# A convolution-sequence layer on one core: x in two scaled f16 halves, with the inverse scale in the softmax weights, in place of three bf16 parts

## What was changed

x is scaled for each token by a power of two and kept as two f16 halves in `xp`. ScalarE squares each token (with a sum) at j = 0 and writes the high half at j = 2, each as four instructions of 512 columns; VectorE makes the scale and its inverse in five small instructions at j = 1, and the low half at j = 3. `e_parts` makes a second set of weights, `ep2`, from the exponentials times the inverse scale; the sums with the masks go on using `ep`. The subtraction into `yz` (`x_rest`), `x_part2` and `x_part3` are gone, and the waits that `x_rest` had for `yz` stand in `add_attention`. In the set-up the squares of `b1` move behind `exp_scores(0)`.

```diff
-        xp = sb("xp", [P, NP, NT, D], bf16)
+        xp = sb("xp", [P, 2, NT, D], f16)
...
# ScalarE
-            def x_part2(n):
-                act.wait_ge(d1_ready, n + 1)
+            def x_squares(n, slot):
+                act.wait_ge(dma_x[slot], x_loaded(n, slot))
                 if not isinstance(n, int) or n > 0:
                     act.wait_ge(xbar_done, n)
+                    act.wait_ge(x_scale_ready, n)
                 if not isinstance(n, int) or n > 1:
                     act.wait_ge(dma_oT, 32 * (n - 1))
-                act.activation(xp[:, 1], yz[:, :, :], ACT.Copy).then_inc(x2_ready, 1)
+                for t in range(NT):
+                    act.activation(xp[:, 1, t].bitcast(bf16), xb[:, slot, t], ACT.Square,
+                                   accum_out=xsq[:, t:t + 1]).then_inc(x_squared, 1)
+
+            def x_high(n, slot):
+                act.wait_ge(x_scale_ready, n + 1)
+                for t in range(NT):
+                    act.activation(xp[:, 0, t], xb[:, slot, t], ACT.Copy, scale=xsc[:, t:t + 1]).then_inc(xhi_ready, 1)
...
-            evacuate_xT(range(0, 2))
-            x_part2(0)
-            evacuate_xT(range(2, NC))
+            x_squares(0, 0)
+            evacuate_xT(range(NC))
...
+                    if j == 0:
+                        x_squares(b + 1, 1 - slot)
                     if j == 2:
-                        x_part2(b + 1)
+                        x_high(b + 1, 1 - slot)
                         exp_scores(b + 1)
# VectorE
-            def x_rest(n, slot):
...
-                dve.tensor_tensor(yz[:, :, :], xb[:, slot], x_top[:, slot, :, 1::2], ALU.subtract).then_inc(d1_ready, 1)
-
-            def x_part3(n):
...
-                dve.tensor_tensor(xp[:, 2], yz[:, :, :], xp[:, 1], ALU.subtract).then_inc(x3_ready, 1)
+            def x_scale(n):
...
+            def x_low(n, slot, ts):
+                dve.wait_ge(x_scale_ready, n + 1)
+                for t in ts:
+                    dve.wait_ge(xhi_ready, NT * n + t + 1)
+                    dve.scalar_tensor_tensor(xp[:, 1, t], xb[:, slot, t], xsc[:, t:t + 1], xp[:, 0, t],
+                                             ALU.mult, ALU.subtract).then_inc(xlo_ready, 1)
 
             def e_parts(n):
...
+                dve.tensor_tensor(e2[:, :, :], ee[:, :, :], xisc[:, :].unsqueeze(2).broadcast_to([P, NT, NH]),
+                                  ALU.mult).then_inc(e2_split, 1)
                 dve.tensor_tensor(ee[:, :, :], ee[:, :, :], ep[:, :, 0], ALU.subtract).then_inc(e_split, 1)
+                dve.tensor_copy(ep2[:, :, 0], e2[:, :, :]).then_inc(e2_split, 1)
...
+                dve.tensor_tensor(e2[:, :, :], e2[:, :, :], ep2[:, :, 0], ALU.subtract).then_inc(e2_split, 1)
...
+                dve.tensor_copy(ep2[:, :, 1], e2[:, :, :]).then_inc(e2_split, 1)
...
+                dve.tensor_tensor(ep2[:, :, 2], e2[:, :, :], ep2[:, :, 1], ALU.subtract).then_inc(e2_split, 1)
# TensorE, weighted_x
                 te.wait_ge(e_split, 3 * (n + 1))
+                te.wait_ge(e2_split, 5 * (n + 1))
...
-                        for g in range(NP):
-                            w = (NP - g) * NH
-                            part = xp[:, g, t, c * P:(c + 1) * P] if g else x_top[:, slot, t, 2 * c * P + 1:2 * (c + 1) * P:2]
-                            te.matmul(aux[0][:, c * W:c * W + w], part,
-                                      ep[:, t, 0:NP - g].rearrange("p g h -> p (g h)"),
-                                      start=(t == 0 and g == 0), stop=(t == NT - 1 and g == NP - 1))
+                        for a in range(2):
+                            w = (NP - a) * NH
+                            te.matmul(aux[0][:, c * W:c * W + w], xp[:, a, t, c * P:(c + 1) * P],
+                                      ep2[:, t, 0:NP - a].rearrange("p g h -> p (g h)"),
+                                      start=(t == 0 and a == 0), stop=(t == NT - 1 and a == 1))
```

More of the change, by code:

```diff
@@ L81, in conv_seq_kernel @@
         ep = sb("ep", [P, NT, NP, NH], bf16)
+        e2 = sb("e2", [P, NT, NH])
+        ep2 = sb("ep2", [P, NT, NP, NH], bf16)
+        xsq = sb("xsq", [P, NT])
+        xpw = sb("xpw", [P, NT])
+        xsc = sb("xsc", [P, NT])
+        xisc = sb("xisc", [P, NT])
         rmx = sb("rmx", [P, NH])
@@ L114, in conv_seq_kernel @@
             "p (q c n) -> p q c n", q=4, c=NC)
-        x_top = xb[:, :, :, :].rearrange("p s t f -> p s (t f)").bitcast(bf16).rearrange("p s (t f) -> p s t f", t=NT)
         xT1_st = xb[:, 0]
@@ L132, in conv_seq_kernel @@
         oT_slot1 = oT[:, 1].rearrange("p a t c k -> p (a t c k)").bitcast(f32).rearrange("p (j n) -> p j n", j=NC)
-        gz = [xp[:, a].rearrange("p t f -> p (t f)").bitcast(f16) for a in range(2)]
+        gz = [xp[:, a].rearrange("p t f -> p (t f)") for a in range(2)]
         w2_st = [y2[:, :, :], oT_slot1, o1b[:, 1], o1b[:, 0]]
@@ L170, in conv_seq_kernel @@
         w1hi_ready, w1lo_ready, w2hi_ready, w2lo_ready = sem("w1hi_ready"), sem("w1lo_ready"), sem("w2hi_ready"), sem("w2lo_ready")
-        d1_ready, x2_ready, x3_ready = sem("d1_ready"), sem("x2_ready"), sem("x3_ready")
+        x_squared, x_scale_step, x_scale_ready = sem("x_squared"), sem("x_scale_step"), sem("x_scale_ready")
+        xhi_ready, xlo_ready, e2_split = sem("xhi_ready"), sem("xlo_ready"), sem("e2_split")
         ffn1_done, ffn2_done, last_acc_done = sem("ffn1_done"), sem("ffn2_done"), sem("last_acc_done")
@@ L396, in high_w2 @@
                                scale=sc[:, 3:4]).then_inc(w2hi_ready, 1)
-            evacuate_xT(range(0, 2))
-            x_part2(0)
-            evacuate_xT(range(2, NC))
+            x_squares(0, 0)
+            evacuate_xT(range(NC))
             act.wait_ge(dma_wqT, 16)
             act.activation(squares, wqT_st, ACT.Square, accum_out=bnd[:, 4:5]).then_inc(wq_squares, 1)
-            act.wait_ge(dma_small, 16)
-            act.activation(b1S[:, :], cols[:, 0:NJ], ACT.Square, scale=2.0 ** 0.5, accum_out=sqp[:, 4:5]).then_inc(b1_squares, 1)
+            x_high(0, 0)
             act.wait_ge(wq_scale, 1)
@@ L407, in _ @@
             exp_scores(0)
+            act.wait_ge(dma_small, 16)
+            act.activation(b1S[:, :], cols[:, 0:NJ], ACT.Square, scale=2.0 ** 0.5, accum_out=sqp[:, 4:5]).then_inc(b1_squares, 1)
             squares_w1(0)
@@ L499, in scores_shift @@
                                   ALU.subtract).then_inc(rs_ready, 1)
-            def x_rest(n, slot):
[L503 to L507, removed]
-                if not isinstance(n, int) or n > 0:
-                    dve.wait_ge(o1b_ready, n)
-                dve.tensor_tensor(yz[:, :, :], xb[:, slot], x_top[:, slot, :, 1::2], ALU.subtract).then_inc(d1_ready, 1)
@@ L512, in x_part3 @@
-            def x_part3(n):
[L513 to L516, removed]
-                dve.tensor_tensor(xp[:, 2], yz[:, :, :], xp[:, 1], ALU.subtract).then_inc(x3_ready, 1)
+            def x_scale(n):
+                k = 4 * n
+                dve.wait_ge(x_squared, NT * (n + 1))
+                if not isinstance(n, int) or n > 0:
+                    dve.wait_ge(xhi_ready, NT * n)
+                    dve.wait_ge(xlo_ready, NT * n)
+                dve.tensor_scalar(xsq[:, :], xsq[:, :], 1e-36, None, ALU.max).then_inc(x_scale_step, 1)
+                dve.wait_ge(x_scale_step, k + 1)
+                dve.tensor_scalar(xpw[:, :].bitcast(u32), xsq[:, :].bitcast(u32), 1, 0x7F800000,
+                                  ALU.logical_shift_right, ALU.bitwise_and).then_inc(x_scale_step, 1)
+                dve.wait_ge(x_scale_step, k + 2)
+                dve.tensor_scalar(xsc[:, :].bitcast(u32), xpw[:, :].bitcast(u32), 0x7F800000, None,
+                                  ALU.bitwise_xor).then_inc(x_scale_step, 1)
+                dve.tensor_scalar(xisc[:, :], xpw[:, :], 2.0 ** 50, None, ALU.mult).then_inc(x_scale_step, 1)
+                dve.wait_ge(x_scale_step, k + 4)
+                dve.tensor_scalar(xsc[:, :], xsc[:, :], 2.0 ** -51, None, ALU.mult).then_inc(x_scale_ready, 1)
@@ L521, in e_parts @@
                 dve.wait_ge(e1_ready, n + 1)
+                dve.wait_ge(x_scale_step, 4 * n + 4)
+                dve.tensor_tensor(e2[:, :, :], ee[:, :, :], xisc[:, :].unsqueeze(2).broadcast_to([P, NT, NH]),
+                                  ALU.mult).then_inc(e2_split, 1)
+                dve.wait_ge(e2_split, 5 * n + 1)
                 dve.tensor_tensor(ee[:, :, :], ee[:, :, :], ep[:, :, 0], ALU.subtract).then_inc(e_split, 1)
+                dve.tensor_copy(ep2[:, :, 0], e2[:, :, :]).then_inc(e2_split, 1)
                 dve.wait_ge(e_split, 3 * n + 1)
                 dve.tensor_copy(ep[:, :, 1], ee[:, :, :]).then_inc(e_split, 1)
+                dve.wait_ge(e2_split, 5 * n + 2)
+                dve.tensor_tensor(e2[:, :, :], e2[:, :, :], ep2[:, :, 0], ALU.subtract).then_inc(e2_split, 1)
                 dve.wait_ge(e_split, 3 * n + 2)
```

(27 more changed lines are left out.)

## The program it belongs to

```python
q = x @ Wq.T + _pe(S, D)[:, None, None, :]
q5 = jnp.swapaxes(q.reshape(H, Wd, S, NH, depth), 2, 3)
k_t = jnp.swapaxes(q5, 3, 4)
bmm_qk = jnp.einsum('hwink,hwijm->hwinm', q5 * scale, k_t)
qk = jax.nn.softmax(bmm_qk, axis=-1)
qk = jnp.einsum('hwink,hwijm->hwinm', qk, k_t)
attn_weights = jax.nn.softmax(qk, axis=-1)
out = jnp.einsum('hwijk,hwikn->hwijn', attn_weights, q5)
attn_out = out.reshape(S, H, Wd, NH * depth) @ Wfc.T
o1 = _ln(x + attn_out, g1, be1)
ffn = jax.nn.relu(o1 @ W1.T + b1) @ W2.T + b2
return _ln(o1 + ffn, g2, be2)
```

## The kernel as it stood

| what | value |
|---|---|
| median of 3 runs (lowest, highest) | 1431.52 us (1429.85, 1432.53) |
| the profiled execution: its own time, its span | 1432.18 us, 1430.4 us |
| granted TensorE clock, mean of the span | 0.993 of full speed |
| VectorE busy | 1010.4 us, 71% of the span, 2178 instructions |
| ScalarE busy | 476.0 us, 33% of the span, 622 instructions |
| GpSimd busy | 70.1 us, 5% of the span |
| DMA | 65.35 MB moved, mean 46 GB/s |

### One profiled run, no edit

One profiled execution on the slowest core, in us unless ns is written; L12 is line 12 of the kernel. 1 busy time (PEld: TensorE's weight loads), 2 busy tenths in 40 slices (PEclk: granted clock), 3 DMA queues, 4 the chain that ended last, 5 costly groups with the idle time before them and its releaser, 6 DMA issues.

```text
span 1430.4 us, 21095 instructions
## 1 busy us (share of the span) xinstructions
PE 1412.5 (99%) x7879; PEld 674.9 (47%) x7879; DVE 1010.4 (71%) x2178; ACT 476.0 (33%) x622; POOL 70.1 (5%) x93
## 2 busy tenths in 40 slices
PE   7999999999999999999999999999999999999998
PEld 6544444444444444444444444444444444444443
DVE  5888786777767777786777767777786777854524
ACT  5653333233332323333233332323333233332322
POOL 0100000000000000000000000000000000000001
PEclk8999999999999999999999999999999999999999
DMA  9302010120201102011110201102011110100100
GB/s 353 112 1 62 30 46 17 63 30 30 63 1 63 30 30 62 31 39 25 63 30 30 62 2 63 30 30 62 24 40 30 62 30 30 30 1 30 30 30 30
DMA packets 76809, 65.35 MB, mean 46 GB/s; under 512 B 64160, under 2 KB 65952, under 8 KB 72736
## 3 DMA queue, kind: packets, MB, share of 16 engines
q1 hardware_dynamic: 76272, 63.71, 15.2%
q10 hardware_dynamic: 432, 0.27, 0.1%
HBM read 31.47 MB, written 16.78 MB: 34 GB/s over the span
## 4 chain that ended last, share of the span: by engine, by line
PE 97%; DVE 1%; ACT 1%; DMA 0%; POOL 0%; issue 0%; POOLq 0%; DVEq 0%
PE hps L919 46%; PE acc L943 15%; PE acc L948 15%; PE acc L944 15%; PE aux L861 1%; PE aux L892 1%; PE aux L882 1%; PE hps L982 1%; DMA masks_sb<-in_masks 0%; PE aux L976 0%; PE acc L969 0%; PE aux L866 0%; POOL var_eps L304 0%; DVE y L831 0%; DVE bn L823 0%
## 5 line engine op out<-in xcount | busy, mean ns | idle before, releaser
L919 PE MATMUL hps<-oT,w1hi 128*128 128x512 f16 x2040 | 606.8, 379 | 0.0
L344 ACT ACTIVATE hhi<-hps,b1S,cc 128x512 f16<-128x512 f32 x250 | 194.2, 777 | 859.8 <-PE hps L919 859.7
L610 DVE TENSOR_TENSOR hlo<-hf,hhi 128x512 f16<-128x512 f32 x250 | 172.8, 692 | 311.3 <-ACT hf L348 310.9
L919 PE MATMUL hps<-oT,w1lo 128*128 128x512 f16 x1020 | 386.6, 379 | 0.0
L944 PE MATMUL acc<-w,hhi 128*128 128x512 f16 x996 | 377.4, 379 | 0.0
L943 PE MATMUL acc<-w,hhi 128*128 128x512 f16 x996 | 377.3, 379 | 0.0
L919 PEld LDWEIGHTS hps<-oT,w1hi 128*128 128x128 f16 x2040 | 199.7, 98 | 241.0 <-issue 0.6
L481 DVE SCALAR_TENSOR_TENSOR scr<-xb,wrB 128x512 f32<-128x512 f32 x448 | 286.7, 687 | 0.0
L948 PE MATMUL acc<-w,hlo 128*128 128x512 f16 x996 | 255.6, 379 | 0.0
L348 ACT ACTIVATE hf<-hps,b1S,cc 128x512 f32<-128x512 f32 x250 | 192.0, 768 | 0.0
L919 PEld LDWEIGHTS hps<-oT,w1lo 128*128 128x128 f16 x1020 | 99.8, 98 | 120.3
(11 more groups left out here) (165 smaller groups left out, 798.1 us busy)
## 6 DMA issues: line engine op xcount, KB each, us to landing
xb<-in_x SPq DMA_DIRECT2D x16, 1024.0 KB, 5.3
out_y<-y SPq DMA_DIRECT2D x15, 1024.0 KB, 3.9
w<-in_w1T SPq DMA_DIRECT2D x4, 1024.0 KB, 14.2
y<-in_w2T SPq DMA_DIRECT2D x2, 1024.0 KB, 9.6
o1b<-in_w2T SPq DMA_DIRECT2D x2, 1024.0 KB, 16.3
peb<-in_pe_parts SPq DMA_DIRECT2D x48, 32.0 KB, 4.5
w1lo<-in_wqT SPq DMA_DIRECT2D x1, 1024.0 KB, 8.3
w1lo<-in_wfc SPq DMA_DIRECT2D x1, 1024.0 KB, 10.5
```

The source lines that it names most:

```text
L344: act.activation(hhi[:, s], hps[s][:, :], ACT.Relu, bias=b1S[:, j:j + 1], scale=c1).then_inc(hhi_ready, 1)
L610: dve.tensor_tensor(hlo[:, s], hf[:, s], hhi[:, s], ALU.subtract).then_inc(hlo_ready, 1)
L919: mm = te.matmul(hps[s][:, :].rearrange("p (t k) -> p t k", t=NT), w[:, c, cols_], oT[:, slot, o, :, c], start=(k == 0), stop=(k == 3 * NC ...
```

## A guess before measuring

The prediction took TensorE, busy 99% of the span, to bound the kernel. 1431.5 us less 6.3 us for the small matmuls plus 0.3 us for one more wait gave 1425.5 us, range 1421.5 to 1428.5 us.

## On the chip

Change in run time: -0.4%.

| what | before | after |
|---|---|---|
| median of 5 runs (lowest, highest) | 1431.52 us (1428.54, 1432.53) | 1424.62 us (1424.58, 1425.49) |
| the profiled execution: its own time, its span | 1432.18 us, 1430.4 us | 1424.60 us, 1422.4 us |
| granted TensorE clock, mean of the span | 0.993 | 0.996 |
| VectorE busy | 1010.4 us, 71% | 1001.6 us, 70% |
| ScalarE busy | 476.0 us, 33% | 525.4 us, 37% |

What follows compares the result with a forecast made beforehand.

Steps and rivals of the forecast that it cites:

- main step: Weighted sum on TensorE: 32 small matmuls instead of 48 in each block, 6.3 us off over 16 blocks.
- A matmul costs 24.6 ns, and 16 of them 0.39 us a block: Weighted sum: 1.18 us for 48 matmuls; the remaining ones, with 24 or 16 columns, taken at the same 24.6 ns.
- A few hundredths of a microsecond a block for one more wait: Ahead of the remaining small matmuls: one more wait may give back at most 0.5 us in all; 0.3 us counted.
- VectorE and ScalarE stay out of the chain: Split and low half end near 508, TensorE takes them at 511.44: 3 us of slack; ScalarE's added work fits its gaps.
- Nothing for the set-up: Set-up: longer split ends near 21.5 us, TensorE is in its own sums until about 22.2; nothing counted for it.
- The sum: Whole kernel: 1431.5 us less 6.3 us plus 0.3 us gives 1425.5 us; chance 0.86 of faster by over 0.2%.
- The way it could have ended slower: Split and low half 5 us later: TensorE waits 2 us in each of 16 blocks, about 1457 us; slower, chance 0.05.

## Afterwards

### Why the prediction was right, and where it was not

The prediction of 1425.5 us stands beside a measured 1424.62 us. Its main step, 16 matmuls fewer in each block's weighted sum on an engine that bounds the kernel, is the main cause: with those matmuls alone left out of the old kernel, in the 15 blocks behind the first, it took 1425.15 us against 1430.19 us (ratio 0.9963, 0.9949 to 0.9976), and with as many put back there the changed kernel took 1431.02 us, 1.0002 of the old one (0.9993 to 1.0011). Point by point:

- **A matmul costs 24.6 ns, and 16 of them 0.39 us a block: right.** The weighted sum's busy time fell by 0.398 us a block, and a block in the middle of the run from 86.04 to 85.65 us. The 32 that remain, with 24 or 16 columns, go at 24.7 ns, as 48 with 24, 16 or 8 columns did: the number of columns makes no difference here. The Trainium skill's page "TensorE: Matmul & The Clock Gate", under "Wait — 56ns, not 53.3ns?", states that starts of matmuls never come closer than about 25 ns, however few the columns; the trace agrees, with 24.7 ns.
- **A few hundredths of a microsecond a block for one more wait, 0.3 us in the sum: not seen.** The block lost the whole 0.39 us.
- **VectorE and ScalarE stay out of the chain: right in all blocks but the first.** In a block in the middle VectorE ended 3.8 us ahead of TensorE, where 3 us had been counted. The eight small steps of the weights took 1.10 us and not the 1.6 us that were allowed, the low half of x 2.73 us and not 2.29. In block 0 TensorE waited 1.6 us, which it had not done before. There VectorE also splits the weights of both feed-forward matrices, and from the first small step to the end of the low half it took 3.74 us instead of 2.76. With two of the four low halves left out in that block alone the wait was gone, and the block was 1.65 us shorter. The step failed because the slack was read from one regular block and taken for all of them.
- **Nothing for the set-up: wrong.** The set-up's own weighted sum counted as 0.4 us of matmuls among sixteen, but not what stands behind it. (TensorE did not wait for the longer split of the weights there; that part held.) The old kernel with that one sum cut from 48 to 32 matmuls took 1429.41 us against 1430.87 us (ratio 0.9989, 0.998 to 0.9998), about 1.5 us for 0.4 us of matmuls; the changed kernel with 16 put back there took 1425.88 us against 1424.62 us, a difference inside the noise. That there is more than the matmuls is shown by the clock and not by the times: in the traces it stayed at 0.50 until 27 to 28 us with 48 matmuls in that sum, and until 22 to 24 us with 32, so that the matmuls behind it ran at 2.4 instead of 1.2 GHz (ten of them in 2.54 us instead of 4.46).
- **The sum.** 6.3 us of matmuls less 0.3 us was the forecast. The runs show the matmuls, about 1 us more from the clock of the set-up (an estimate, the 1.5 us above less 0.4), and 1.6 us given back in block 0; the two terms that were left out nearly cancel, so that the forecast came within 0.9 us is in part luck. The measured gain is 6.2 us, between 4.2 and 8.3. The two profiled executions differ by 8.0 us of span, as the one before was among the longest of its kernel (1432.18 us, where others took 1428.5 us).
- **The way it could have ended slower**, a wait of 2 us in every block for the weights or the low half, was the right kind of risk in the wrong number of places: one block of sixteen.

What stays open: why the time that lies outside the span is 2.2 us in the changed kernel and 1.8 us in the old one, and why the changed kernel with 16 matmuls put back into each block behind the first spread over 2.6 us (1429.52 to 1432.12 us) at mean clocks of 0.996 and 0.997.

### What to carry to other kernels

Where one engine is full and its matmuls are small, count instructions and not columns: here those of 8 to 24 columns cost 24.6 to 24.7 ns each, and the third of them that went came straight off the end. Slack of the other engines has to be read in each kind of block, first and last too: here the first one carried set-up work on the same engine. And set one profiled execution beside the spread of the runs before a difference in the set-up is explained: a few microseconds there can be the clock.

### What the runs showed of the hardware

- In the traces, how long the granted clock stayed low in the set-up went with the work in one short stretch. With 48 small matmuls in the set-up's weighted sum it rose from 0.50 at 27 to 28 us (three traces), with 32 at 22 to 24 us (four traces), in the old kernel and the changed one alike, while from 20 to 24 us the records show TensorE busy for 4.00 of 4.00 us either way. The moment of the fall does not explain it: the low stretch lasted 6.8 us in each of the four and 10.2 to 13.7 us in the three. It is not so in every execution: of 30 runs of the old kernel, with 48, five had a mean clock of 0.997, as high as any run of the old kernel with 32 in that sum. A second stretch at 0.50, of a little over 3 us between 45 and 53 us, came in three of the seven traces. The Trainium skill's page "TensorE: Matmul & The Clock Gate", under "What's actually happening", states that the throttled state is the default and that activity releases it. The rise, which came with TensorE at work in all seven traces, agrees; the default is not seen here, as the first 6 us, without a matmul, read 1.00. What brought the fall is not shown either: in the old kernel it came at 14.5 us, inside an unbroken run of 32 matmuls of 8 columns (12.23 to 17.1 us). Which property of the 16 matmuls delayed the rise is not shown.
- The small matmuls cost nearly the same at both levels: in the old kernel 48 took 1.26 us at 0.50 and 1.18 us at 1.00, while the ten of Wfc, with 256 columns, took 4.46 us at 0.50 and 2.54 us where most of them ran at 1.00.
- The old kernel's time went with that clock from run to run: 1428.5 to 1428.9 us at a mean of 0.997, 1431.9 to 1432.7 us at 0.993.
- Four instructions of 512 elements took longer than one of 2048, though the operations differ too: ScalarE's scaled high half took 2.55 us as four where a copy took 1.91 us as one, and VectorE's low half, with a multiplication, 2.73 us as four where the subtraction took 2.29 us as one.
